# A graph layer's sums stage: one-hot tiles moved from VectorE to GpSimd, node numbers made local by ScalarE, accumulators zeroed in pieces

## The chip, the cores and the metric

The kernel runs on one core of one Trainium2 chip. A core has a matrix engine (TensorE, PE in the rows), a vector engine (VectorE, DVE), an activation engine (ScalarE, ACT), GpSimd (POOL) and SyncE (SP), which here only issues transfers. Each engine runs its own queue of instructions in order, and they meet through semaphores. The metric is the device time of one execution in microseconds (us); the times before are the median of three runs.

## What is computed

The whole program is one layer of a graph network: an edge attention part, a linear attention part and a mixture of experts over 12,500 nodes and 200,000 edges, sorted by target node. The change touches only the sums over the edges of a node:

```
ex = jnp.exp(alpha - amax[dst])                                  # 200000 x 8 heads
denom = jax.ops.segment_sum(ex, dst, num_segments=n)
attn = ex / jnp.maximum(denom[dst], 1e-10)
out = jax.ops.segment_sum(h_src * attn[..., None], dst, num_segments=n)   # 12500 x 256
```

The kernel sums `h_src * ex` (256 columns) and `ex` (8 columns) together, and divides in the next stage.

## The kernel before

Edges lie in 1568 tiles of 128. Four tiles (GT = 4) make a group, 392 groups in all. The nodes lie in 98 windows of 128. `edge_sums` goes through 492 steps (STEPS); a step handles one group against one window, so a group that crosses into the next window comes up in two steps. Tables made in `prepare` give for each step its group (`g_int`), its window (`w_int`) and the first node of that window (`w_node`).

In a step s, four things are made and used, each in a double buffer (index s mod 2):

- `mm` (line 1597, VectorE): four 128x128 one-hot tiles, 1 where an edge's target is the node of that column. One instruction adds the window's first node to the column number `jrow` and compares with `dst`.
- `x[..., 0:C]` (line 1605, VectorE): the group's 4x256 gathered rows `hg` times the weights `ex`.
- `x[..., C:CX]` (line 1620, ScalarE): the weights themselves.
- `p_o` (line 1635, TensorE): four f32 matmuls of 128x128 by 128x264, one for each tile, summed in one of four banks. The records show two passes for each, 8 in a step.

Two steps later VectorE adds `p_o` to the window's accumulator (`add`, line 1590). The whole accumulator, 128 x 25872 numbers, is zeroed ahead of the first step (line 1582).

What sets the order: VectorE's queue is written out by hand as mm(s), x(s), add(s-2). The instructions that write the double buffers of step s wait until the matmuls of step s-2 are done (`o_s`). TensorE waits for mm(s), x(s) and the weights. GpSimd has nothing to do in this stage. SyncE loads the groups from DRAM into a ring of four; a slot is loaded again once x of the group that was in it is done. Loops are rolled in turns of 12 steps; the first 12 steps are written out ahead of the loop.

The tile names in the rows are: `sum_mm`, `sum_x`, `sum_hg`, `sum_dst`, `sum_p_o` of this stage; `acc_acc` the accumulator; `edge_ex` the weights; `all_jrow` the column numbers.

Of the kernel before, what the change touches and what calls it, by code (L numbers as in the profile page):

```python
# [17 lines left out]
ALU = mybir.AluOpType  # L18
ACT = mybir.ActivationFunctionType
AX = mybir.AxisListType  # L20

P = 128
# [5 lines left out]
NW = -(-N // P)  # L28
# [8 lines left out]
GT = 4  # L37
# [13 lines left out]
UE = 4  # L51
# [7 lines left out]
STEPS = -(-(T // GT + NW - 1) // UE) * UE  # L59


def run(eng, count, unroll, body, tail=0, times=1):

    wide = unroll * times
    for s in range(wide):
        body(s, s % unroll, s // unroll)  # L70
    turns = (count - wide - tail) // wide
    with eng.Fori(0, turns) as it:
        for k in range(wide):
            body(it * wide + (wide + k), k % unroll, it * times + (times + k // unroll))
    for s in range((turns + 1) * wide, count):
        body(s, s % unroll, s // unroll)


def since(s, n):

    return not isinstance(s, int) or s >= n
# [59 lines left out]
def prepare(nc, t, r, ph):  # L141
# [13 lines left out]
    with Phase(nc, "prep") as f:  # L155
        x = f.sb("x", [P, L])
# [21 lines left out]
        st = f.sb("st", [P, count])  # L178
        wc = f.sb("wc", [P, count])
        acc = f.ps("acc", [P, 2, 512])  # L180
# [26 lines left out]
        block = f.block()  # L207
# [73 lines left out]
        def _(dve):  # L281
            V = nc.vector
            link = Link(dve, link_s)
# [58 lines left out]
            link(V.tensor_scalar(wc[:, :], st[:, :], float(NW - 1), None, ALU.min))  # L342
            link(V.tensor_copy(ph.g_int[:, :], gs[:, :]))
            link(V.tensor_copy(ph.w_int[:, :], wc[:, :]))
            link(V.tensor_scalar(ph.w_node[:, :], st[:, :], float(P), None, ALU.mult))

        @block.tensor
        def _(pe):
# [1189 lines left out]
def edge_sums(nc, t, r, ph, ex, acc):  # L1538

    with Phase(nc, "sum") as f:  # L1540
        dst = f.sb("dst", [P, T], I32)
        hg = f.sb("hg", [P, R, GT, CX])
        x = f.sb("x", [P, 2, GT, CX])
        mm = f.sb("mm", [P, 2, GT, P])
        start = f.sb("start", [1, T // GT], I32)
        p_o = f.ps("p_o", [P, UE, 512])
        gat = f.sems("gat", R)
        start_in = f.sem("start_in")
        dst_in, landed, x_s, den_s, m_s, o_s, acc_s = (
            f.sem(s) for s in ("dst_in", "landed", "x", "den", "m", "o", "acc"))  # L1550
        block = f.block()
        G = T // GT

        @block.sync
        def _(sp):
            sp.dma_start(start[:, :], t["d_start"][None, :]).then_inc(start_in, 16)
            sp.dma_start(dst[:, :], t["dst_col"]).then_inc(dst_in, 16)
            sp.wait_ge(start_in, 16)

            def land(g, k, turn):  # L1560

                sp.wait_ge(gat[k], turn * 16 + 16)
                sp.sem_inc(landed, 1)  # L1563

            def body(g, k, turn):
                if since(g, LAG):
                    land(g - LAG, (k - LAG) % R, turn - 1 if k < LAG else turn)
                if since(g, R):

                    begin = sp.value_load(start[0:1, bass.ds(g - R + 1, 1)], min_val=1, max_val=STEPS)  # L1570
                    sp.wait_ge(x_s, begin)
                sp.dma_start(hg[:, k, :, :].rearrange("p k c -> p (k c)"),
                             t["d_g"][:, bass.ds(g * (GT * CX), GT * CX)]).then_inc(gat[k], 16)

            run(sp, G, R, body)
            for g in range(G - LAG, G):
                land(g, g % R, g // R)
            sp.wait_ge(dst_in, 16)

        @block.vector  # L1580
        def _(dve):
            nc.vector.memset(acc[:, :, :], 0.0).then_inc(acc_s, 1)
            dve.wait_ge(dst_in, 16)

            def add(s, u):
                w = dve.value_load(ph.w_int[0:1, bass.ds(s, 1)], min_val=0, max_val=NW - 1)
                dve.wait_ge(o_s, s + 1)
                dve.wait_ge(acc_s, s + 1)
                sl = acc[:, bass.ds(w, 1), :].rearrange("p a c -> p (a c)")
                nc.vector.tensor_tensor(sl, sl, p_o[:, u, 0:CX], ALU.add).then_inc(acc_s, 1)  # L1590

            def body(s, u, turn):
                v = u % 2
                g = dve.value_load(ph.g_int[0:1, bass.ds(s, 1)], min_val=0, max_val=G - 1)
                if since(s, 2):
                    dve.wait_ge(o_s, s - 1)
                nc.vector.scalar_tensor_tensor(mm[:, v, :, :], r.jrow[:, None, :].broadcast_to([P, GT, P]),  # L1597
                                               ph.w_node[:, bass.ds(s, 1)],
                                               dst[:, bass.ds(g * GT, GT), None].broadcast_to([P, GT, P]),
                                               ALU.add, ALU.is_equal).then_inc(m_s, 1)  # L1600
                dve.wait_ge(landed, g + 1)
                dve.sem_inc(r.hold, 1)
                eg = ex[:, bass.ds(g * (GT * H), GT * H)].rearrange("p (k h) -> p k h", h=H)
                rows_g = hg[:, bass.ds(g & (R - 1), 1), :, 0:C].rearrange("p a k (h d) -> p (a k) h d", d=D)
                nc.vector.tensor_tensor(x[:, v, :, 0:C].rearrange("p k (h d) -> p k h d", h=H), rows_g,  # L1605
                                        eg[:, :, :, None].broadcast_to([P, GT, H, D]), ALU.mult).then_inc(x_s, 1)
                if since(s, 2):
                    add(s - 2, (u - 2) % UE)

            run(dve, STEPS, UE, body, times=3)  # L1610
            for s in (STEPS - 2, STEPS - 1):
                add(s, s % UE)

        @block.scalar
        def _(act):
            def body(s, u, turn):
                g = act.value_load(ph.g_int[0:1, bass.ds(s, 1)], min_val=0, max_val=G - 1)
                if since(s, 2):
                    act.wait_ge(o_s, s - 1)
                nc.scalar.copy(x[:, u % 2, :, C:CX],  # L1620
                               ex[:, bass.ds(g * (GT * H), GT * H)].rearrange("p (k h) -> p k h", h=H)).then_inc(den_s, 1)

            run(act, STEPS, UE, body, times=3)

        @block.tensor
        def _(pe):
            def body(s, u, turn):
                v = u % 2
                pe.wait_ge(m_s, s + 1)
                pe.wait_ge(den_s, s + 1)  # L1630
                pe.wait_ge(x_s, s + 1)
                if since(s, UE):
                    pe.wait_ge(acc_s, s - UE + 2)
                for k in range(GT):
                    last = nc.tensor.matmul(p_o[:, u, 0:CX], mm[:, v, k, :], x[:, v, k, :],  # L1635
                                            start=(k == 0), stop=(k == GT - 1))
                last.then_inc(o_s, 1)

            run(pe, STEPS, UE, body, times=3)
# [516 lines left out]
```

## Time and profile before

| | before |
|---|---|
| median of 3 runs | 4946.55 us |
| lowest and highest | 4940.29 and 4948.57 us |
| the profiled execution | 4938.23 us |
| its span, first to last instruction | 4936.7 us |
| sums stage, first to last step of VectorE | 2888.8 to 4037.3 us |
| zeroing ahead of it | 21.6 us |

The sums stage is about 1150 us of 4937, and the only stage that the change touches. It is read in the stretch from 2890 to 4037 us from the span's start. The stage after it (`node_update`) is of use for another reason: there GpSimd and VectorE work on SBUF tiles of known size side by side, and alone.

### The profile page before, as it was taken

Reading aid. Unit: us, or ns where it says so; the run is one execution under the profiler, and the core shown is the slowest. Engines: PE = TensorE matmul, PEld = TensorE weight load, DVE = VectorE, ACT = ScalarE, POOL = GpSimd, SP = SyncE. Lnnn points to the kernel's source line nnn. Section 1 sums busy time; section 2 is a strip of 40 time slices with the busy share of each in tenths; the row PEclk is TensorE's granted clock in tenths of the full one; section 3 lists DMA queues with packets and bytes.
Section 4 is the critical chain, followed back from the end, with each engine's and each line's share of the span. In section 5 each row is a group of like instructions: output and inputs, shape, how many; then the busy total and the mean of one; then the engine's idle time right before and its main releaser. Section 6 shows DMA issues by size and latency. Waiting matters only on the chain. (4 is left out here: it accounts for less than half of the span.)

```text
span 4936.7 us, 92173 instructions
## 1 busy us (share of the span) xinstructions
PE 3933.4 (80%) x19772; PEld 2705.5 (55%) x19772; DVE 3885.8 (79%) x8318; ACT 1672.8 (34%) x4609; POOL 2042.9 (41%) x2276
## 2 busy tenths in 40 slices
PE   5999576757787788877787268888888877799999
PEld 4667455534343444434343145666666657688888
DVE  5666577769898988889897989999999999344444
ACT  3444122225565655656565310000000002222222
POOL 3555477767776767676765000000000016122222
PEclk8999787879988988899897579999999985799999
DMA  4555688879898989898988047766655544111111
GB/s 155 196 196 196 222 305 283 279 238 322 288 317 270 324 272 316 284 315 287 308 291 274 9 139 206 209 197 189 183 175 167 163 133 149 63 38 38 38 38 36
DMA packets 449760, 1000.71 MB, mean 203 GB/s; under 512 B 84835, under 2 KB 294047, under 8 KB 449095
## 3 DMA queue, kind: packets, MB, share of 16 engines
q1 hardware_dynamic: 373602, 785.22, 47.5%
q0 software_dynamic: 75312, 212.14, 14.8%
q8 instruction: 96, 1.57, 0.1%
q14 instruction: 186, 1.52, 0.1%
q10 hardware_dynamic: 564, 0.26, 0.0%
HBM read 670.18 MB, written 327.22 MB: 202 GB/s over the span
## 5 line engine op out<-in xcount | busy, mean ns | idle before, releaser
L1195 POOL DMA_INDIRECT edge_ex<-d_h,score_sring x1225 | 1167.1, 953 | 464.5 <-issue 439.9
L1635 PE MATMUL sum_p_o<-sum_x,sum_mm 128*128 128x264 f32 x3936 | 998.5, 397 | 177.5 <-DVE sum_x L1605 158.0
L1635 PEld LDWEIGHTS sum_p_o<-sum_x,sum_mm 128*128 128x128 f32 x3936 | 709.4, 190 | 466.6 <-issue 369.6
L1361 PE MATMUL score_p_hd<-score_hw,score_mt 128*128 128x264 bf16 x4704 | 767.6, 307 | 215.6 <-ACT score_pr L1294 205.6
L1220 DVE TENSOR_TENSOR score_pr<-score_rel,score_p_hd 128x512 f32<-128x512 f32 x980 | 670.1, 684 | 136.1 <-PE score_p_hd L1361 56.6
L1361 PEld LDWEIGHTS score_p_hd<-score_hw,score_mt 128*128 128x128 bf16 x4704 | 435.9, 105 | 520.3 <-issue 254.3
L1288 ACT ACTIVATE score_rel<-score_p_enc 128x512 f32<-128x512 f32 x980 | 585.2, 598 | 198.6 <-PE score_p_enc L1350 194.3
L1744 POOL TENSOR_TENSOR acc_acc<-acc_acc,edge_ex 128x256 f32 (+1 forms) x98 | 78.7, 835 | 1368.8 <-DVE acc_acc L1702 1368.8
L1605 DVE TENSOR_TENSOR sum_x<-sum_hg,edge_ex 128x1024 f32 x492 | 599.5, 1219 | 5.0 <-SPq L1563 2.8
L1227 DVE TENSOR_REDUCE score_red<-score_pr 128x16 f32<-128x528 f32 x784 | 544.9, 695 | 0.0
L1350 PE MATMUL score_p_enc<-score_ew,score_ea 36*128 36x256 bf16 x1960 | 417.2, 297 | 119.4 <-DVE score_mt L1212 56.7
L1620 ACT COPY sum_x<-edge_ex 128x32 f32 x492 | 107.1, 218 | 1064.2 <-PE sum_p_o L1635 1062.3
L1597 DVE SCALAR_TENSOR_TENSOR sum_mm<-all_jrow,edge_w_node,sum_dst 128x512 f32<-128x512 f32 x492 | 369.6, 751 | 44.9 <-issue 28.7
L1960 PE MATMUL ffn_p_f<-ffn_xT,edge_ex 128*128 128x256 f32 x1568 | 349.1, 381 | 15.6 <-DMA ffn_xT<-d_xfT 15.6
L1997 ACT ACTIVATE edge_ex<-ffn_p_f,acc_b 128x256 f32<-128x256 f32 x392 | 185.6, 474 | 483.4 <-PE ffn_p_f L1960 483.4
L1950 PE MATMUL ffn_p_y<-edge_ex 128*128 128x256 f32 x1568 | 346.3, 379 | 0.0
L952 POOL DMA_INDIRECT edge_ex<-d_h,mix_sring x294 | 294.2, 1001 | 107.3 <-issue 86.9
L1960 PEld LDWEIGHTS ffn_p_f<-ffn_xT,edge_ex 128*128 128x128 f32 x1568 | 299.8, 191 | 56.8 <-DMA ffn_xT<-d_xfT 15.6
L1294 ACT COPY score_pr<-score_p_hd 128x16 f32<-128x16 f32 x980 | 182.0, 186 | 430.4 <-DVE score_pr L1220 423.3
L1350 PEld LDWEIGHTS score_p_enc<-score_ew,score_ea 36*128 36x128 bf16 x1960 | 111.6, 96 | 385.0 <-issue 285.7
L1950 PEld LDWEIGHTS ffn_p_y<-edge_ex 128*128 128x128 f32 x1568 | 297.9, 190 | 40.5
L1313 ACT CAST score_dl<-score_dl 128x512 bf16<-128x512 uint8 x490 | 304.8, 622 | 19.9 <-DMA score_dl<-d_loc 18.7
(257 smaller groups left out, 5290.3 us busy)
## 6 DMA issues: line engine op xcount, KB each, us to landing
sum_hg<-d_g SPq DMA_DIRECT2D x392, 528.0 KB, 3.6
d_g<-edge_ex SPq DMA_DIRECT2D x217, 924.0 KB, 12.7
score_hw<-d_hw SPq DMA_DIRECT2D x392, 198.0 KB
score_dl<-d_loc SPq DMA_DIRECT2D x98, 320.0 KB
edge_ex<-d_h,score_sring POOLq DMA_INDIRECT x1225
d_hw<-node_hsp SPq DMA_DIRECT2D x14, 1386.0 KB, 6.7
score_hwx<-d_hw SPq DMA_DIRECT2D x98, 198.0 KB
node_x<-in_x SPq DMA_DIRECT2D x16, 896.0 KB, 5.8
```

What stands on the lines that cost most here:

```text
L1195: nc.gpsimd.indirect_dma_start(hg[:, k, j, :], None, t["d_h"][:, :], bass.IndirectOffsetOnAxis(sring[:, k, j:j + 1], 0)).then_inc(gat[k], 16)
L1220: nc.vector.tensor_tensor(pr[:, v, :, :, 0:D], rel[:, v, :].rearrange("p (k h d) -> p k h d", k=2, d=D), p_hd[:, v, :, H:CX].rearrange("p ...
L1227: nc.vector.tensor_reduce(o[:, u % 2, k * 2 * H:(k + 1) * 2 * H], pr[:, v, :, :, :].rearrange("p k h d -> p (k h) d"), AX.X, ALU.add).then ...
L1288: nc.scalar.activation(rel[:, v, :], p_enc[:, v, :], ACT.Relu).then_inc(rel_s, 1)
L1313: nc.scalar.copy(dl[:, b, o:o + W], dl8[:, b, o:o + W]).then_inc(wide_s, 1)
L1350: last = nc.tensor.matmul(p_enc[:, v, k * C:(k + 1) * C], ea[:, b, o:o + P], ew[:, :], start=True, stop=True)
L1361: last = nc.tensor.matmul(p_hd[:, v, k, 0:CX], mt[:, z, e:e + P], table, start=(part == 0), stop=(part == 2))
L1597: nc.vector.scalar_tensor_tensor(mm[:, v, :, :], r.jrow[:, None, :].broadcast_to([P, GT, P]), ph.w_node[:, bass.ds(s, 1)], dst[:, bass.ds( ...
L1605: nc.vector.tensor_tensor(x[:, v, :, 0:C].rearrange("p k (h d) -> p k h d", h=H), rows_g, eg[:, :, :, None].broadcast_to([P, GT, H, D]), A ...
L1635: last = nc.tensor.matmul(p_o[:, u, 0:CX], mm[:, v, k, :], x[:, v, k, :], start=(k == 0), stop=(k == GT - 1))
L1950: last = nc.tensor.matmul(p_y[:, u, b, :], hT[:, u, j, b * P:(b + 1) * P], q.w2[:, j // FK, j % FK, :], start=(j == 0), stop=(j == J - 1))
L1960: last = nc.tensor.matmul(p_f[:, j % 4, 0:B * P], q.w1[:, j // FK, k, (j % FK) * P:(j % FK + 1) * P], xT[:, u, k, :], start=(k == 0), stop ...
```

## The change

- `w_node` holds minus the window's first node.
- ScalarE makes `local` = dst - first node (128x4) for each step, ahead of its copy of the weights, and waits once at the start for `dst` to have landed.
- GpSimd makes the four tiles of `mm`, one instruction each, by comparing `jrow` with one column of `local`. It waits for `local` of the step, and for the matmuls of step s-2.
- VectorE's queue becomes x(s), add(s-2). TensorE waits for the same three things as before, of which mm now comes from GpSimd.
- The accumulator is zeroed in one piece of 14 windows ahead of the first step, and in 12 pieces of 7 windows, one behind x in each of steps 0 to 11; an add waits for the piece it needs.

```
-            link(V.tensor_scalar(ph.w_node[:, :], st[:, :], float(P), None, ALU.mult))
+            link(V.tensor_scalar(ph.w_node[:, :], st[:, :], float(-P), None, ALU.mult))
...
+        local = f.sb("local", [P, 2, GT])
...
         @block.vector
         def _(dve):
-            nc.vector.memset(acc[:, :, :], 0.0).then_inc(acc_s, 1)
-            dve.wait_ge(dst_in, 16)
+            HEAD, PART = 14, 7
+            PARTS = (NW - HEAD) // PART
+            nc.vector.memset(acc[:, 0:HEAD, :], 0.0).then_inc(zero_s, 1)
 
             def add(s, u):
+                dve.wait_ge(zero_s, 1 + min(s + 1, PARTS) if isinstance(s, int) else 1 + PARTS)
                 w = dve.value_load(ph.w_int[0:1, bass.ds(s, 1)], min_val=0, max_val=NW - 1)
                 dve.wait_ge(o_s, s + 1)
-                dve.wait_ge(acc_s, s + 1)
+                if since(s, 1):
+                    dve.wait_ge(acc_s, s)
...
-                nc.vector.scalar_tensor_tensor(mm[:, v, :, :], r.jrow[:, None, :].broadcast_to([P, GT, P]),
-                                               ph.w_node[:, bass.ds(s, 1)],
-                                               dst[:, bass.ds(g * GT, GT), None].broadcast_to([P, GT, P]),
-                                               ALU.add, ALU.is_equal).then_inc(m_s, 1)
...
+                if isinstance(s, int) and s < PARTS:
+                    a = HEAD + PART * s
+                    nc.vector.memset(acc[:, a:a + PART, :], 0.0).then_inc(zero_s, 1)
                 if since(s, 2):
                     add(s - 2, (u - 2) % UE)
...
+                nc.scalar.activation(local[:, u % 2, :], dst[:, bass.ds(g * GT, GT)], ACT.Identity,
+                                     bias=ph.w_node[:, bass.ds(s, 1)]).then_inc(local_s, 1)
                 nc.scalar.copy(x[:, u % 2, :, C:CX],
                                ex[:, bass.ds(g * (GT * H), GT * H)].rearrange("p (k h) -> p k h", h=H)).then_inc(den_s, 1)
 
+            act.wait_ge(dst_in, 16)
             run(act, STEPS, UE, body, times=3)
+
+        @block.gpsimd
+        def _(pool):
+            def body(s, u, turn):
+                v = u % 2
+                pool.wait_ge(local_s, s + 1)
+                pool.sem_inc(r.pool_hold, 1)
+                if since(s, 2):
+                    pool.wait_ge(o_s, s - 1)
+                    pool.sem_inc(r.pool_hold, 1)
+                for k in range(GT):
+                    last = nc.gpsimd.tensor_scalar(mm[:, v, k, :], r.jrow[:, :], local[:, v, k:k + 1], None, ALU.is_equal)
+                last.then_inc(m_s, 1)
+
+            run(pool, STEPS, UE, body, times=3)
...
                 if since(s, UE):
-                    pe.wait_ge(acc_s, s - UE + 2)
+                    pe.wait_ge(acc_s, s - UE + 1)
```

VectorE's queue, step 2 of the sums stage, before (edge_g_int and edge_w_int are the tables that give group and window):

```order
L1594 TENSOR_LOAD edge_g_int
L1594 ISA x2
L1597 ISA
L1597 SCALAR_TENSOR_TENSOR sum_mm<-all_jrow,edge_w_node,sum_dst 128x512
L1601 REGISTER_ALU
L1605 REGISTER_ALU
L1605 ISA
L1605 TENSOR_TENSOR sum_x<-sum_hg,edge_ex 128x4x256
L1586 TENSOR_LOAD edge_w_int
L1586 ISA x2
L1590 ISA
L1590 TENSOR_TENSOR acc_acc<-acc_acc,sum_p_o 128x264
```

The same place in the changed kernel:

```order
L1598 TENSOR_LOAD edge_g_int
L1598 ISA x2
L1601 REGISTER_ALU
L1605 REGISTER_ALU
L1605 ISA
L1605 TENSOR_TENSOR sum_x<-sum_hg,edge_ex 128x4x256
L1609 MEMSET acc_acc 128x1848
L1589 TENSOR_LOAD edge_w_int
L1589 ISA x2
L1594 ISA
L1594 TENSOR_TENSOR acc_acc<-acc_acc,sum_p_o 128x264
```

The one-hot instruction is gone from VectorE, and a zeroing piece stands between x and add in the first 12 steps; from step 12 on that row is missing too.

GpSimd's queue at the start of the sums stage, changed kernel (before, it went from the scores stage, L1195, straight to the next stage, L1744):

```order
L1195 DMA edge_ex<-d_h,score_sring 128x264 x7
L72 REGISTER_ALU
L72 COMPARE_AND_BRANCH
L109 UNCONDITIONAL_BRANCH
L1631 UNCONDITIONAL_BRANCH
L1641 ISA
L1641 TENSOR_SCALAR sum_mm<-all_jrow,sum_local 128x128 x48
L72 UNCONDITIONAL_BRANCH
```

The 48 are the four tiles of the 12 steps ahead of the loop; the loop goes on with four a step.

## Rows read from the trace of the kernel before

**Rows 1.** Stages by window: engine busy us, granted clock, DMA share, GB/s.

```profile
core 0: us, PE busy (x) PEld busy (x) DVE busy (x) ACT busy (x) POOL busy (x), PEclk, DMA share, GB/s
2860.00:2900.00 40.00, 9.82 (x30) 7.14 (x29) 29.76 (x12) 2.12 (x9) 0.00 (x0) 0.54 0.32 102
2900.00:3100.00 200.00, 163.53 (x648) 116.02 (x646) 181.77 (x243) 17.63 (x81) 0.00 (x0) 1.00 0.71 208
...
3500.00:3700.00 200.00, 176.34 (x697) 125.30 (x698) 193.94 (x262) 19.16 (x88) 0.00 (x0) 1.00 0.59 176
```

**Rows 2.** Groups of instructions: count, busy us, mean ns, idle before, releasers.

```profile
L1605 DVE TENSOR_TENSOR sum_x<-sum_hg,edge_ex 128x1024 f32 x492 | 599.5, 1219 | 5.0 <-SPq L1563 2.8 <-issue 1.3
L1597 DVE SCALAR_TENSOR_TENSOR sum_mm<-all_jrow,edge_w_node,sum_dst 128x512 f32<-128x512 f32 x492 | 369.6, 751 | 44.9 <-issue 28.7 <-PE sum_p_o L1635 3.0
L1590 DVE TENSOR_TENSOR acc_acc<-acc_acc,sum_p_o 128x264 f32 x492 | 207.7, 422 | 1.6 <-PE sum_p_o L1635 1.4 <-DVE acc_acc L1590 0.2
```

**Rows 3.** Timeline of one step: start, us, engine, line, operation [idle before].

```profile
3233.60 2.02 PE L1635 MATMUL sum_p_o<-sum_x,sum_mm 128*128 128x264 f32 x8 [0.32 <-DVE sum_x L1605]
3233.70 0.75 DVE L1597 SCALAR_TENSOR_TENSOR sum_mm<-all_jrow,edge_w_node,sum_dst 128x512 f32<-128x512 f32 x1
3234.37 1.22 DVE L1605 TENSOR_TENSOR sum_x<-sum_hg,edge_ex 128x1024 f32 x1
3235.51 0.42 DVE L1590 TENSOR_TENSOR acc_acc<-acc_acc,sum_p_o 128x264 f32 x1
3235.74 0.22 ACT L1620 COPY sum_x<-edge_ex 128x32 f32 x1 [2.12 <-PE sum_p_o L1635]
...
3235.84 2.02 PE L1635 MATMUL sum_p_o<-sum_x,sum_mm 128*128 128x264 f32 x8 [0.23 <-DVE sum_x L1605]
3236.42 0.75 DVE L1597 SCALAR_TENSOR_TENSOR sum_mm<-all_jrow,edge_w_node,sum_dst 128x512 f32<-128x512 f32 x1 [0.49 <-issue]
```

**Rows 4.** Line 1597 alone: duration min/median/max, first and last start.

```profile
L1597 DVE SCALAR_TENSOR_TENSOR sum_mm<-all_jrow,edge_w_node,sum_dst x492: 628/752/754, 2888.8 to 4033.0; 128x512 f32<-128x512 f32 x164
```

**Rows 5.** Waits between 2895 and 4035 us: total, times, longest.

```profile
ACT sum_x L1620 <- PE sum_p_o L1635: 1031.5, 489, 2.8
...
PE sum_p_o L1635 <- DVE sum_x L1605: 128.2, 422, 1.0
```

**Rows 6.** Timeline of the stage's start.

```profile
2864.97 49.76 SPq L1572 DMA_DIRECT2D sum_hg<-d_g  x13
2867.28 21.62 DVE L1582 MEMSET acc_acc<- 128x25872 f32 x1 [11.73 <-issue]
...
2890.72 8.47 PE L1635 MATMUL sum_p_o<-sum_x,sum_mm 128*128 128x264 f32 x24 [29.58 <-DVE sum_x L1605]
...
2912.85 0.75 DVE L1597 SCALAR_TENSOR_TENSOR sum_mm<-all_jrow,edge_w_node,sum_dst 128x512 f32<-128x512 f32 x1
```

**Rows 7.** Groups of GpSimd in other stages.

```profile
L564 POOL TENSOR_TENSOR node_xb<-node_x,node_off 128x256 f32<-128x256 f32 x98 | 71.0, 724 | 0.0
...
L408 POOL TENSOR_TENSOR node_x_tmp<-node_x_mv,all_power 128x7 f32<-128x7 f32 x14 | 2.9, 206 | 5.4 <-DVE node_x_mv L402 5.4
...
L550 POOL MEMSET all_power<- 128x7 f32 x1 | 0.1, 103 | 0.0
```

**Rows 8.** Timelines of the next stage: GpSimd's add and VectorE's product, alone.

```profile
4038.89 2.44 DVE L1702 TENSOR_TENSOR acc_acc<-acc_acc,upd_den 128x256 f32<-128x256 f32 x7
...
4045.53 3.44 POOL L1744 TENSOR_TENSOR acc_acc<-acc_acc,edge_ex 128x256 f32<-128x256 f32 x5
```

**Rows 9.** The same two side by side, from two narrow windows of the timeline.

```profile
4052.91 1.76 POOL L1744 TENSOR_TENSOR acc_acc<-acc_acc,edge_ex 128x256 f32<-128x256 f32 x2
4053.15 1.80 DVE L1702 TENSOR_TENSOR acc_acc<-acc_acc,upd_den 128x256 f32<-128x256 f32 x2
...
4053.77 1.76 POOL L1744 TENSOR_TENSOR acc_acc<-acc_acc,edge_ex 128x256 f32<-128x256 f32 x2
4054.01 0.94 DVE L1702 TENSOR_TENSOR acc_acc<-acc_acc,upd_den 128x256 f32<-128x256 f32 x1
```

More of the change, by code:

```diff
@@ L1548, in edge_sums @@
         start_in = f.sem("start_in")
-        dst_in, landed, x_s, den_s, m_s, o_s, acc_s = (
-            f.sem(s) for s in ("dst_in", "landed", "x", "den", "m", "o", "acc"))
+        dst_in, landed, x_s, den_s, m_s, o_s, acc_s, zero_s, local_s = (
+            f.sem(s) for s in ("dst_in", "landed", "x", "den", "m", "o", "acc", "zero", "local"))
         block = f.block()
```

## The prediction, written before the changed kernel ran

> **What bounds the kernel now.** I read the stages first, then the groups, then one step of the timeline. In the sums stage VectorE is busy 194 of 200 us, TensorE 176, ScalarE 19 and GpSimd not at all [rows 1]: the stage runs at VectorE's pace. The three VectorE instructions of a step take 0.75, 1.22 and 0.42 us [rows 2], and since each starts a little before the last one's end, a step has a cadence of 0.67 + 1.14 + 0.44 = 2.25 us by their starts [rows 3]. The first and the last one-hot instruction start at 2888.8 and 4033.0 us [rows 4]. Without the slow start, from step 10 at 2912.85 [rows 6] to step 491, the mean is (4033.0 - 2912.85) / 481 = 2.33 us; the extra 0.08 are stops such as the 0.49 us marked issue [rows 3]. The waits agree: TensorE waits for x on VectorE, in 422 of the steps, and ScalarE waits for TensorE only because its double buffer is full [rows 5].
>
> TensorE's own floor: 8 records in 2.02 us, the last of which is 0.386 us long, so they start (2.02 - 0.386) / 7 = 0.233 us apart, and 8 of them take 1.87 us. If VectorE no longer sets the pace, no step goes under 1.87. That is the most to be had: 0.46 us in each of some 480 steps, 220 us.
>
> **The change part by part.**
>
> VectorE loses 0.75 us a step. Left are x and add, 1.14 + 0.44 = 1.58 us a step, under TensorE's 1.87. VectorE is no bound by itself.
>
> ScalarE gains one 128x4 instruction; the nearest row is its copy of 128x32, 0.22 us [rows 3]. With it ScalarE is busy under 0.5 us a step. It counts only in GpSimd's start: TensorE's matmuls of step s-2 end, ScalarE starts 0.12 us after (3233.60 + 2.02 to 3235.74 [rows 3]), takes 0.22, and GpSimd starts some 0.15 later, at 0.49 us.
>
> GpSimd gets four one-input instructions of 128 elements a step. The trace has none. With two inputs, 7 elements take 0.206 us and 256 take 0.724 [rows 7]: 2.08 ns an element, and 128 would take 0.46. Writing 7 elements without an input takes 0.103. The upper bound is thus 0.46. For the lower I take the 0.103 and half of 2.08 ns for 121 more elements, since one of the two reads is gone: 0.23. A fixed part halfway between the one without an input and the one with two (0.155), and half the slope (0.126), give **t = 0.28 us**, which I take. It is an estimate, 4t = 1.12 us a step, and the weakest number here.
>
> Are these four beside VectorE's x, or do they exclude it? This decides the sum. In the next stage, VectorE's product of two SBUF tiles, alone, has a cadence of 2.44 / 7 = 0.35 us; GpSimd's add beside another kind of VectorE work has 3.44 / 5 = 0.69 [rows 8]. Side by side, both start every 0.86 us: GpSimd at 4052.91 and 4053.77, VectorE at 4053.15 and 4054.01 [rows 9]. They take turns. One after the other would be 1.04, so 0.18 us (an instruction's start) overlaps and the rest doesn't. x is such a product of two SBUF tiles, of 1024 elements. I take it that it takes turns with the one-hot instructions as well. [...]
>
> The step then is a loop over two steps, since the buffers are double. From the end E of the matmuls of s-2: 0.12 until x(s) starts, which has asked before GpSimd (0.12 against 0.49); 1.22 for x; less 0.18 of overlap; 4t for the tiles; 0.22 to TensorE (the idle that x leaves before a matmul is 0.23 to 0.32 [rows 3]); 2.02 for the matmuls. 2T = 0.12 + 1.22 - 0.18 + 1.12 + 0.22 + 2.02 = 4.52, **T = 2.26 us**. By turns alone: 1.22 + 1.12 - 0.18 = 2.16, less than that. The stops of 0.49 us fall on VectorE, which is then idle over 0.6 us a step, and are covered. So a step goes from 2.33 to 2.26, and 480 steps give 0.07 x 480 = **34 us**.
>
> With t at 0.23, T = (3.40 + 0.92) / 2 = 2.16 and the gain 82 us; at 0.46, T = 2.62 and the loss 139 us. Even is 4t = 1.26, t = 0.315: the forecast is close to it. The Trainium skill (GPSIMD Engine Reference, Elementwise) gives 769 ns for 512 elements at best, which makes an estimate of 0.19 us for 128; with it alone T would be 2.08 and the gain 120 us, and no run here shows it yet.
>
> The zeroing: 21.62 us for 25872 elements [rows 6] is 0.84 ns each. The head, 3696 elements, takes 3.1 us, each of the 12 pieces 1.54. Before, step 0 starts at 2888.8. After, x(0) can start at 2867.3 + 3.1 = 2870.4 if its rows have landed; they are issued from 2864.97, and the zeroing hid that until now, so up to a few us late is possible. In steps 0 to 9 VectorE then needs 1.58 + 1.54 = 3.1 us a step, ten of them 31 us. TensorE's clock was 0.54 in this stretch [rows 1], that is mostly its lower level of 1.2 GHz after it had done nothing for 30 us, and the first 24 records took 8.47 us where 3 x 1.87 would do; I leave 1.5 us for it. Step 10 starts at 2870.4 + 31 + 1.5 = 2903 against 2912.85 before: **9 us** gained, 4 to 12 by the two doubts.
>
> TensorE's wait on the accumulator is renumbered only, `w_node` is negative at no cost, and two more semaphores are cleared at the end by SyncE: nothing. The transfers keep up: 0.71 of the DMA engines' time at most [rows 1], and a stage 3% shorter makes that 0.73.
>
> The sum against the profiled execution: 4938.2 - 34 - 9 = 4895. The median of the runs is 8.3 us above that execution, so 4903 us, 0.9% less.
>
> **The rivals.**
>
> *No turns* (the one-input instruction does not exclude x). Then GpSimd starts at 0.49: 2T = 0.49 + 1.12 + 0.22 + 2.02 = 3.85, T = 1.93, and 0.40 x 480 + 9 = 201 us gained: 4745 us. For it: no row has a one-input GpSimd instruction. Against it: the turns of rows 9, which I see no reason to tie to GpSimd's second input.
>
> *x comes between the tiles* (slower). Turns go by who asks first. The fourth tile asks at E + 0.12 + 1.22 - 0.18 + 3t = E + 1.16 + 3t; x(s+1) asks 0.12 after the next end, which comes at least 1.87 after E, so at 1.99, and in the even rhythm at 2.38. If x(s+1) asks first, the last tile of s, for which TensorE waits, stands behind a whole x: 1.22 - 0.18 = 1.04 us more in the loop of two steps. 2T = 4.52 + 1.04, T = 2.78, and 0.45 x 480 - 9 = 207 us lost: 5154 us. It can begin from t = 0.28 (1.16 + 3t = 1.99) after two steps close together, and must from t = 0.41. For it: TensorE does two steps back to back whenever both are ready, which makes just that short distance, and the even rhythm has nothing that restores it. Against it: at 0.28 or less it doesn't occur.
>
> *The tiles are only slow*, t from 0.33 to 0.46 in the even rhythm: T = 2.36 to 2.62, a loss of 5 to 130 us, at its middle 5010 us.
>
> **How the numbers follow.** Forecast with t from 0.2 to 0.31: 0.40. Within 0.2% (about what a measurement of this kernel can tell from no change), t of 0.31 to 0.33: 0.08. Slow tiles: 0.12. x between the tiles: 0.25. No turns: 0.15. Faster 0.40 + 0.15 = 0.55, same 0.08, slower 0.37. The predicted time is that of the likeliest, 4903; its own range is 4825 to 4950. The range of all goes from 4750, which leaves out half of the rival without turns, to 5170, which takes in most of the rival with x between the tiles.
>
> **What would show each step.** In the changed kernel's profile: the mean duration of the GpSimd one-hot instruction, about 280 ns where nothing blocks it; x longer than 1.22 us, or GpSimd's first tile of a step starting only after x's end (turns); TensorE's wait put down to GpSimd instead of x; the distance of TensorE's steps, 2.26 even, or 1.9 and 3.7 in alternation (x between the tiles), or 1.9 (no turns); and in the start, step 10 of x at about 2903 us. I am wrong if the one-input instruction costs much over 0.3 us, or if turns don't bind it.

## The result, and the profile after

| | before | changed |
|---|---|---|
| median of this comparison's runs | 4947.34 us | 5381.17 us |
| the profiled execution | 4938.23 us | 5296.66 us |
| its span | 4936.7 us | 5295.4 us |
| sums stage, first to last matmul record | 2890.7 to 4036.7 us | 2887.1 to 4395.6 us |
| mean distance of its 492 steps | 2.33 us | 3.07 us |

The changed kernel is slower: the ratio is 1.0723, 95% interval 1.0706 to 1.0741. Two of its four runs (5452 and 5465 us) were disturbed ones and raise the median; the ratio leaves them out. The sums stage alone is 362 us longer, and the span 359. The prediction was 4903 us, range 4750 to 5170: the sign and the range are both wrong.

A step's mean distance is worked out everywhere as the last less the first start of TensorE's matmuls, by 491. Here it is (4395.6 - 2887.1) / 491 = 3.07.

The groups of the changed kernel's page (count, busy us, mean ns, idle before, releasers), which answer to [rows 2]:

```profile
L1641 POOL TENSOR_SCALAR sum_mm<-all_jrow,sum_local 128x128 f32<-128x128 f32 x1968 | 1506.1, 786 | 200.3 <-ACT sum_local L1623 200.3
...
L1656 PE MATMUL sum_p_o<-sum_x,sum_mm 128*128 128x264 f32 x3936 | 1013.2, 401 | 510.5 <-POOL sum_mm L1641 510.5
...
L1605 DVE TENSOR_TENSOR sum_x<-sum_hg,edge_ex 128x1024 f32 x492 | 649.2, 1319 | 677.9 <-PE sum_p_o L1656 671.8
```

GpSimd's 1968 instructions take 786 ns in the mean, where 280 were forecast. x went from 1219 to 1319 ns. TensorE waits 510.5 us for GpSimd's tiles. One stretch of 200 us, as [rows 1]:

```profile
core 0: us, PE busy (x) PEld busy (x) DVE busy (x) ACT busy (x) POOL busy (x), PEclk, DMA share, GB/s
3300.00:3500.00 200.00, 134.26 (x526) 94.19 (x524) 108.31 (x132) 26.71 (x132) 200.00 (x264) 1.00 0.49 147
```

GpSimd is busy 200.00 of 200 us; it sets the pace. VectorE has 108. One step of the timeline, as [rows 3]:

```profile
3402.28 1.35 DVE L1605 TENSOR_TENSOR sum_x<-sum_hg,edge_ex 128x1024 f32 x1 [1.36 <-PE sum_p_o L1656]
3402.84 1.63 PEld L1656 LDWEIGHTS sum_p_o<-sum_x,sum_mm 128*128 128x128 f32 x8 [1.42 <-POOL sum_mm L1641]
3402.84 2.05 PE L1656 MATMUL sum_p_o<-sum_x,sum_mm 128*128 128x264 f32 x8 [1.00 <-POOL sum_mm L1641]
3403.55 0.42 DVE L1594 TENSOR_TENSOR acc_acc<-acc_acc,sum_p_o 128x264 f32 x1
...
3405.04 0.30 ACT L1623 ACTIVATE sum_local<-sum_dst,edge_w_node 128x4 f32 x1 [2.65 <-PE sum_p_o L1656]
...
3405.89 1.63 PEld L1656 LDWEIGHTS sum_p_o<-sum_x,sum_mm 128*128 128x128 f32 x8 [1.42 <-POOL sum_mm L1641]
3405.89 2.05 PE L1656 MATMUL sum_p_o<-sum_x,sum_mm 128*128 128x264 f32 x8 [1.00 <-POOL sum_mm L1641]
```

TensorE starts every 3.05 us. In narrow windows of the same place GpSimd's tiles start at 3401.61, 3402.19, 3402.77, 4 x 0.58 apart if nothing is in the way; but the one of 3402.77 falls on x (3402.28 to 3403.63), ends 0.47 after x does, and the next starts only at 3404.08. So a step is three distances of 0.58 and one of 1.31: 3.05. Of this, 2.32 is GpSimd's own work and 0.73 is x in its way.

The line of the tiles by itself (duration least, median, longest; first and last start):

```profile
L1641 POOL TENSOR_SCALAR sum_mm<-all_jrow,sum_local x1968: 597/601/3023, 2881.2 to 4393.2; 128x128 f32<-128x128 f32 x197
```

An undisturbed tile takes 0.60 us, 0.58 from start to start. The long ones are one in each step: 492 of the 1968 last over 0.70 us. The turns aren't strict: the tile that was already running (3402.19 to 3402.79) went on beside x and kept its 0.60 us, and x took 1.35 in place of 1.22.

### The profile page after: what moved, and what is told of

Read it like the earlier page. It is cut to its first block and busy times, and to the rows that moved or that the text cites. A ratio compares the mean times of both kernels' runs of the same rounds, so it can differ in the third digit from the quotient of the medians.

```text
span 5295.4 us, 95779 instructions
## 1 busy us (share of the span) xinstructions
PE 3959.4 (75%) x19772; PEld 2710.5 (51%) x19772; DVE 3608.2 (68%) x7838; ACT 1766.6 (33%) x5101; POOL 3551.9 (67%) x4244
## 5 line engine op out<-in xcount | busy, mean ns | idle before, releaser
L1641 POOL TENSOR_SCALAR sum_mm<-all_jrow,sum_local 128x128 f32<-128x128 f32 x1968 | 1506.1, 786 | 200.3 <-ACT sum_local L1623 200.3
L1195 POOL DMA_INDIRECT edge_ex<-d_h,score_sring x1225 | 1169.7, 955 | 474.8 <-issue 450.9
L1656 PE MATMUL sum_p_o<-sum_x,sum_mm 128*128 128x264 f32 x3936 | 1013.2, 401 | 510.5 <-POOL sum_mm L1641 510.5
L1605 DVE TENSOR_TENSOR sum_x<-sum_hg,edge_ex 128x1024 f32 x492 | 649.2, 1319 | 677.9 <-PE sum_p_o L1656 671.8
L1623 ACT ACTIVATE sum_local<-sum_dst,edge_w_node 128x4 f32 x492 | 146.2, 297 | 1318.4 <-PE sum_p_o L1656 1310.1
L1999 POOL TENSOR_TENSOR ffn_o<-ffn_o,acc_acc 128x256 f32<-128x256 f32 x98 | 75.4, 789 | 544.7 <-DVE ffn_o L2051 544.7
```

What stands on the lines that cost most here:

```text
L1195: nc.gpsimd.indirect_dma_start(hg[:, k, j, :], None, t["d_h"][:, :], bass.IndirectOffsetOnAxis(sring[:, k, j:j + 1], 0)).then_inc(gat[k], 16)
L1641: last = nc.gpsimd.tensor_scalar(mm[:, v, k, :], r.jrow[:, :], local[:, v, k:k + 1], None, ALU.is_equal)
```

## The experiments

Theory after the result: two causes, the size of a tile (0.58 and not 0.28 us) and the turns with x (0.73 us a step). Rival: the loop through the double buffer, with ScalarE's detour in it, holds the step back, and GpSimd's busy time is only a sign of it. Ratios are to the kernel before, with 95% intervals.

**The pieces alone** (the kernel before; the accumulator is zeroed in the changed kernel's pieces, behind x on VectorE):

```
-            nc.vector.memset(acc[:, :, :], 0.0).then_inc(acc_s, 1)
+            nc.vector.memset(acc[:, 0:HEAD, :], 0.0).then_inc(zero_s, 1)
...
+                if isinstance(s, int) and s < PARTS:
+                    nc.vector.memset(acc[:, a:a + PART, :], 0.0).then_inc(zero_s, 1)
```

> The kernel before with the zeroing in pieces alone; the one-hot tiles stay on VectorE. Theory (VectorE is the bound of the kernel before, so a zeroing piece of 1.6 us in a step is work on the path, and only the time in which VectorE would wait for the first rows to land is hidden): the 21.6 us of zeroing are spent anyway, and 5 us of waiting for the rows come in front; within 6 us of the kernel before, 0 to 0.12% slower. Rival (what the prediction reckoned for the start, 9 us gained): 4938 us.

Measured: 4943.38 us, ratio 1.000 (0.999 to 1.001). Nothing is gained. TensorE starts 19 us earlier (2871.6) and ends 3 us earlier (4033.6). Of both, 5 us belong to the stages ahead, since the zeroing itself starts at 2862.16 and not at 2867.28; counted from there the stage ends 2 us later. The stage's start:

```profile
2868.84 0.75 DVE L1601 SCALAR_TENSOR_TENSOR sum_mm<-all_jrow,edge_w_node,sum_dst 128x512 f32<-128x512 f32 x1 [3.54 <-DMA sum_dst<-in_dst_col]
2870.23 1.23 DVE L1609 TENSOR_TENSOR sum_x<-sum_hg,edge_ex 128x1024 f32 x1 [0.64 <-SPq L1563]
...
2871.79 1.60 DVE L1613 MEMSET acc_acc<- 128x1848 f32 x1 [0.33 <-issue]
...
2875.39 1.60 DVE L1613 MEMSET acc_acc<- 128x1848 f32 x1 [0.34 <-issue]
```

VectorE waits 3.54 us for `dst` and 0.64 for x's rows, which the long zeroing used to hide. Each piece costs 1.60 us and 0.33 ahead of it, so twelve cost 23 us, more than the 21.6 of the whole, and the head's 3.1 come on top.

**Turns taken away** (the changed kernel; x multiplies with a constant tile of ones in PSUM in place of the weights in SBUF, so the numerators are left unweighted):

```
-                eg = ex[:, bass.ds(g * (GT * H), GT * H)].rearrange("p (k h) -> p k h", h=H)
+                eg = p_w[:, :].rearrange("p (k h) -> p k h", h=H)
```

> The changed kernel, in which x takes its second factor from a constant PSUM tile of ones and not from SBUF, so that VectorE's product of a step reads SBUF once; the weights are left out of x. Theory (a tile costs GpSimd 0.58 us by itself, and x keeps GpSimd waiting another 0.73 us a step): GpSimd's tile 0.60 us with no long one among four; a step 0.49 + 4 x 0.58 + 0.1 + 2.05 over two, that is 2.45 us instead of 3.05; some 290 us less than the changed kernel, 60 us more than before. Rival (the 0.58 us is itself drawn out by VectorE, and a tile alone is near the predicted 0.28): a tile of 0.3 us, a step of 1.95 us, some 190 us less than before. Second rival (turns don't matter, GpSimd's long instruction has another cause): no change, 5300 us.

Measured: 5068.49 us, ratio 1.0264 (1.0246 to 1.0282), step 2.62.

```profile
L1644 POOL TENSOR_SCALAR sum_mm<-all_jrow,sum_local x1968: 590/600/611, 2875.2 to 4163.6; 128x128 f32<-128x128 f32 x197
```

Of 1968 tiles the longest now takes 611 ns, where it was 3023, and x is back at 1221 ns. 0.45 us of the step's 0.74 were the turns. This is the rule of the Trainium skill (SBUF — State Buffer, Who interferes with whom), that a VectorE instruction with two SBUF inputs contends with a GpSimd instruction that reads SBUF; here the trace agrees, for a GpSimd instruction with one input, 1.31 against 0.58 us from start to start. What is left, 2.62, is the loop: GpSimd idles 144 us for `local`. It had been expected at 2.45, with GpSimd starting 0.49 us after the matmuls' end. Where it waits for `local`, it starts 0.74 after: 0.15 until ScalarE starts, 0.30 for `local`, 0.29 to the first tile. With 4 x 0.58 and 2.05 for the matmuls that is 2.6 us a step.

**The price of a tile by its form** (on the version without turns, with other GpSimd instructions in place of the comparisons, so one-hot tiles are mostly not made): first a comparison with a column of `local`, one with the constant 5.0, an addition of a column, a comparison of 64 columns; then a subtraction of two tiles, an addition of a constant, a copy, a fill.

> As e2 (no second SBUF input in x, weights left out), with four different instructions in place of the four equal tiles, each on its own line: the tile as it is; the same against the number 5.0 instead of a pointer scalar; an addition instead of the comparison; the tile with 64 columns. The tiles are no one-hot tiles then, so the sums are left out. If a fixed part is the cost: all near 0.58, the 64 columns over 0.5. If the pointer scalar is: the second at 0.45 or less. If the comparison is: the third at 0.45 or less. If the columns are: 64 of them at 0.35 or less.

> As e2, with four other instructions of 128 columns: jrow minus the node number as a product of two tensors (one broadcast), jrow plus 5.0, a copy of jrow, a fill with zero. The sums are left out. By the rows of before, two tensors cost 0.206 us for 7 columns and 0.724 for 256, so the first is expected at 0.46 us. If the scalar form is slow by itself: jrow plus 5.0 at 0.55 and the copy well under it, 0.3 or less. If every GpSimd instruction of 128 columns with an input is slow: all three over 0.4 us. The fill at 0.1 to 0.25 us.

One stretch of 200 us of each (each was executed once; the instructions' times are what is read here):

```profile
L1649 POOL TENSOR_SCALAR sum_mm<-all_jrow,sum_local 128x128 f32<-128x128 f32 x78 | 47.7, 611 | 5.7
L1647 POOL TENSOR_SCALAR sum_mm<-all_jrow,sum_local 128x128 f32<-128x128 f32 x78 | 46.9, 601 | 23.6 <-ACT sum_local L1627 23.6
L1648 POOL TENSOR_SCALAR sum_mm<-all_jrow 128x128 f32<-128x128 f32 x78 | 41.1, 526 | 5.3
L1650 POOL TENSOR_SCALAR sum_mm<-all_jrow,sum_local 128x64 f32<-128x64 f32 x77 | 34.3, 445 | 0.0
```

```profile
L1644 POOL TENSOR_SCALAR sum_mm<-all_jrow 128x128 f32<-128x128 f32 x93 | 49.6, 534 | 6.3
...
L1643 POOL TENSOR_TENSOR sum_mm<-all_jrow,sum_local 128x128 f32<-128x128 f32 x92 | 36.9, 401 | 63.4 <-ACT sum_local L1626 63.4
...
L1645 POOL COPY sum_mm<-all_jrow 128x128 f32<-128x128 f32 x93 | 27.1, 291 | 4.1
L1646 POOL MEMSET sum_mm<- 128x128 f32 x93 | 19.1, 205 | 0.0
```

The form with a scalar is dear whatever it computes: 526 to 611 ns, against 401 with two tensors, 291 for a copy, 205 for a fill. A column from a tile costs 75 ns over a constant. From 64 to 128 columns it is 156 ns more, 2.44 ns a column on a fixed 0.29 us. So none of the four causes that were asked for is the cause by itself: a constant in place of the column wasn't at 0.45 or less, nor was the addition, and half the columns cost 0.45 and neither over 0.5 nor under 0.35.

**Two tiles in place of four** (the changed kernel; the other two stay zero, so half the edges' sums are left out):

```
-                for k in range(GT):
+                for k in range(GT // 2):
```

> The changed kernel with only two of the four tiles made by GpSimd; the other two stay zero, so half of the edges are left out of the sums. Theory (a tile costs 0.58 us, and x, which asks first, keeps GpSimd waiting): GpSimd's work is 1.16 + 0.73 = 1.9 us a step, no longer the bound; the loop of two steps is 0.1 to x, 1.25 of x, 2 x 0.58, 0.05, and 2.1 of matmuls: 4.7, a step of 2.35 us, about the kernel before, 4950 us. Rival (turns matter only where GpSimd is full): a step of 2.05 us, TensorE's floor, 4810 us.

Measured: 4979.94 us, ratio 1.0092 (1.0069 to 1.0115), step 2.45, where 2.35 was expected. GpSimd still has one x in its way in most steps (its mean is 985 ns, its least 590), and waits 202 us for `local`. Even half the tiles on GpSimd is slower than all of them on VectorE.

**Three buffers in place of two**, for the changed kernel, the kernel before, and the version without turns (unweighted again):

```
-        x = f.sb("x", [P, 2, GT, CX])
-        mm = f.sb("mm", [P, 2, GT, P])
+        x = f.sb("x", [P, DEEP, GT, CX])
+        mm = f.sb("mm", [P, DEEP, GT, P])
...
-                    pool.wait_ge(o_s, s - 1)
+                    pool.wait_ge(o_s, s - DEEP + 1)
```

> The changed kernel with three buffers instead of two for x, the one-hot tiles and local (a step waits for the matmuls three steps back). Theory (GpSimd is full: 4 x 0.58 of tiles and 0.73 kept waiting by x): no change, a step of 3.05 us, 5300 us. Rival (the loop of two steps through the double buffer, which the prediction's sum was built on, is the bound): a third buffer takes a third off the loop, a step of 2.4 us, 4980 us.

> The kernel before with three buffers. Theory (VectorE's 2.25 us of work are the bound, and the loop through the double buffer is just below it at 2.24, as v_act2 showed): 0.08 us a step of stops may be hidden, at most 2.28 instead of 2.33: 0 to 25 us less. Rival (VectorE's queue itself needs 2.24 us a step, whatever its work): no change at all.

> e2 (x without a second SBUF input, weights left out) with three buffers. Theory: with turns and loop both gone GpSimd's own four tiles are left, 4 x 0.58 = 2.32 us a step and at most 0.05 between, instead of 2.62: 4930 to 4950 us, no better than the kernel before. Rival (a further wait, such as the landing of the rows): 2.5 us or more, over 5000 us.

Measured: the changed kernel 5321.96 us, ratio 1.0775 (1.0756 to 1.0795); the kernel before 4936.47 us, 0.9998 (0.9989 to 1.0008); without turns 4932.09 us, 0.9986 (0.9975 to 0.9997). So the loop isn't what holds the changed kernel: the rival falls. A step of it takes 3.15 us and not less than 3.07. Without turns and without the loop GpSimd runs through:

```profile
3239.22 7.26 POOL L1645 TENSOR_SCALAR sum_mm<-all_jrow,sum_local 128x128 f32<-128x128 f32 x12
...
3240.74 2.05 PE L1660 MATMUL sum_p_o<-sum_x,sum_mm 128*128 128x264 f32 x8 [0.27 <-POOL sum_mm L1645]
...
3243.06 2.05 PE L1660 MATMUL sum_p_o<-sum_x,sum_mm 128*128 128x264 f32 x8 [0.27 <-POOL sum_mm L1645]
```

2.32 us a step, 4 x 0.58. GpSimd's tiles by themselves are as slow as the whole of VectorE's old queue.

**Half the tiles to ScalarE** (the kernel before; VectorE makes two tiles, ScalarE two, as relu(1 - |column - local|), which is exact for whole numbers), then with the zeroing on GpSimd, then with three buffers too:

```
+                for k in range(NA):
+                    last = nc.scalar.activation(dist[:, v, k, :], r.jrow[:, :], ACT.Abs, bias=local[:, v, k:k + 1])
...
+                nc.scalar.activation(mm[:, v, ND:GT, :], dist[:, v, :, :], ACT.Relu, bias=1.0, scale=-1.0).then_inc(ma_s, 1)
```

> The kernel before with two of four tiles made by ScalarE instead (distance of the column from the node number, then 1 minus it, cut at 0), and two left on VectorE; nothing on GpSimd, zeroing as before. Theory (what failed is the engine chosen, not the idea of taking tiles off VectorE): VectorE 1.14 + 0.44 + 0.40 = 1.98 us a step and its stops of 0.08, TensorE's floor 2.04 (two steps back to back were seen in 4.08 us), ScalarE 1.5 us; a step of 2.08 us instead of 2.33, 4825 us. Rival (ScalarE's chain of three dependent instructions takes the place of VectorE): a step of 2.3 us or more, 4940 us.

> As v_act2, with the accumulator zeroed by GpSimd in 14 pieces. GpSimd's fill of 128 columns took 0.205 us, and of 7 columns 0.103, so 25872 columns take about 21 us, beside VectorE. VectorE starts at the landing of the rows, some 15 us earlier, and has no zeroing: 15 us less than v_act2, 4810 us. Rival (fills exclude VectorE's two-input instructions): the start gains nothing, as v_act2.

> v_act2_zero with three buffers. v_act2 took 0.27 us of work off VectorE and nothing off the step: mm(s) starts 0.55 us after the matmuls of s-2 end, and 0.55 + 0.42 + 1.22 + 0.26 + 2.02 = 4.47 over two steps is 2.24 us. Theory (the loop through the double buffer is the bound there): the step falls to VectorE's 1.98 plus stops or TensorE's 2.04, 2.08 us, and the time to 4800 us, 2.7% less than before. Rival (VectorE's queue needs 2.24 us a step for its loads of registers): no change, 4929 us.

Measured: 4936.38 us, 1.0006 (0.9995 to 1.0016); 4928.85 us, 0.9982 (0.9970 to 0.9994); 4935.00 us, 0.9988 (0.9979 to 0.9997). Nearly nothing, where 4825, 4810 and 4800 us had been expected, although VectorE's one-hot instruction went from 751 to 484 ns. The kernel before with the zeroing alone on GpSimd:

> The kernel before with the accumulator zeroed by GpSimd in 14 pieces, nothing else changed. If fills don't take turns with VectorE: the first x at the landing of the rows, about 8 us after the stage's start instead of 22, 15 us less, 4931 us (0.3%). If they do: VectorE's first steps are drawn out by 21 us in all and nothing is gained. With e1_pieces, which gained nothing on VectorE, it tells whether the start can be shortened at all.

Measured: 4930.70 us, 0.9988 (0.9975 to 1.0001), which can't be told from no change. What holds the step now? In the version with three buffers, the waits from 2895 to 3930 us (total, times, longest) show it:

```profile
DVE sum_mm L1610 <- issue: 150.9, 435, 0.8
PE sum_p_o L1659 <- DVE sum_x L1618: 143.1, 437, 1.0
```

TensorE waits for VectorE, and VectorE waits for nothing that the profile sees, 0.35 us in nearly each step, ahead of the one-hot instruction: "issue". What stands in its queue there is the read of the step's group from a table, and ahead of the add that of the window. The kernel before, the rows of its queue (DVEq):

```profile
L1594 DVEq FUSED_REGOPS  x932: 57/190/190, 2868.9 to 4032.5; - x187
L1594 DVEq TENSOR_LOAD <-edge_g_int x492: 299/301/327, 2868.6 to 4032.2; - x164
...
L1586 DVEq TENSOR_LOAD <-edge_w_int x492: 300/305/319, 2895.2 to 4035.4; - x164
```

A read takes 0.30 us, with 0.19 of arithmetic behind it. New theory: VectorE's queue needs about as long for a step as its engine seemed to need, 2.25 us. Three kernels test it from three sides.

**One read more** (the kernel before):

```
                 g = dve.value_load(ph.g_int[0:1, bass.ds(s, 1)], min_val=0, max_val=G - 1)
+                dve.value_load(ph.g_int[0:1, bass.ds(s, 1)], min_val=0, max_val=G - 1)
```

> The kernel before with one more number read from the group table by VectorE in each step of the sums stage, and not used. Theory (the queue of VectorE needs about as long for a step as its engine does, 2.0 to 2.3 us): the read's 0.3 to 0.5 us come on top nearly whole, the mean step goes from 2.33 to 2.65 to 2.85, and the time is 150 to 250 us more, 5090 to 5190 us. Rival (the queue has a slack of half a microsecond or more behind 2.25 us of engine work): the step stays 2.33 to 2.4 and the time is 4940 to 4970 us.

Measured: 5236.09 us, ratio 1.0599 (1.0579 to 1.0618), step (4335.0 - 2894.8) / 491 = 2.93. A read that nobody uses costs 0.60 us in every step, more than the 0.3 to 0.5 that were expected: in the queue it goes from 3233.75 to the next row at 3234.38, 0.30 + 0.19 + 0.02 us in its rows and the rest between them.

**One read less** (the kernel before with the zeroing on GpSimd; `prepare` writes group * 128 + window of the step before last into one table):

```
-                g = dve.value_load(ph.g_int[0:1, bass.ds(s, 1)], min_val=0, max_val=G - 1)
+                gw = dve.value_load(ph.w_int[0:1, bass.ds(s, 1)], min_val=0, max_val=G * P - 1)
+                g = nc.s_assert_within(gw >> 7, 0, G - 1, ...)
...
-                w = dve.value_load(ph.w_int[0:1, bass.ds(s, 1)], min_val=0, max_val=NW - 1)
+                w = nc.s_assert_within(gw & (P - 1), 0, NW - 1, ...)
```

> The kernel before with the zeroing on GpSimd and one number read a step instead of two; the four one-hot tiles stay on VectorE. Theory (both bounds are near each other: engine work of 2.25 us a step and the queue's about as much): the stops marked issue go, 0.08 us of a step of 2.33, so 20 to 40 us less, 4900 to 4915 us, and not more, since the engine work stays at 2.25. Rival (the queue is no bound): 4930 us, as with two reads.

Measured: 4896.62 us, ratio 0.9920 (0.9905 to 0.9935), step 2.28. The group of the one-hot instruction, from 2890 to 4040 us:

```profile
L1606 DVE SCALAR_TENSOR_TENSOR sum_mm<-all_jrow,edge_w_node,sum_dst 128x512 f32<-128x512 f32 x481 | 360.6, 750 | 4.7 <-issue 0.6
```

Its idle for issue was 28.7 us [rows 2] and is 0.6. Against the kernel that has only the zeroing on GpSimd (4930.70 us) the read is worth 0.7%.

The rows of the queue say it more directly. In the kernel before, the last queue row ahead of the one-hot instruction starts at 3231.33 and, one step on, at 3233.57: 2.24 us. The 14 rows between them follow one another with at most 0.08 us from the end of one to the start of the next, so the queue is full. Half of all its steps take 2.24 us or less. The engine's three instructions need less, as one step with one read shows:

```profile
3241.05 0.42 DVE L1598 TENSOR_TENSOR acc_acc<-acc_acc,sum_p_o 128x264 f32 x1
...
3241.39 0.75 DVE L1606 SCALAR_TENSOR_TENSOR sum_mm<-all_jrow,edge_w_node,sum_dst 128x512 f32<-128x512 f32 x1
3242.05 1.22 DVE L1614 TENSOR_TENSOR sum_x<-sum_hg,edge_ex 128x1024 f32 x1
3243.19 0.42 DVE L1598 TENSOR_TENSOR acc_acc<-acc_acc,sum_p_o 128x264 f32 x1
```

From add to add it is 2.14 us. The one-hot instruction starts 0.34 after the add, where it was 0.44 in the kernel before. So 2.24 was the queue's time for a step, and the engine's is 0.10 less.

**Both together**: one read, two tiles on ScalarE, three buffers, zeroing on GpSimd.

> Two of the four one-hot tiles by ScalarE, three buffers, the zeroing on GpSimd, as in v_act2_deep; and VectorE reads one number a step from its tables, group * 128 + window, and takes both out of it, where it read two. Theory (VectorE's queue is the hidden bound): v_act2_deep has 1.98 us of engine work a step on VectorE and yet a step of 2.27, with 0.28 us of idle marked issue ahead of the one-hot instruction, and a read of a number takes 0.30 + 0.19 us in the queue. With one read less that idle goes and the step falls to TensorE's floor, 2.04 to 2.10 us: some 480 x 0.19 = 90 us less, 4845 us, ratio about 0.98. Rival (the queue has slack and the idle comes from something else, a semaphore's way or the matmuls): the step stays 2.25 to 2.27 and the time 4935 us.

Measured: **4826.81 us, ratio 0.9776 (0.9757 to 0.9796)**, faster than both kernels, with every output computed; the mean step is 2.14. Against the same kernel with two reads (4935.00 us) only the read is new. Whether the third buffer is needed for it wasn't run. Where nothing stops it, a step takes 1.87:

```profile
3239.80 6.66 PE L1660 MATMUL sum_p_o<-sum_x,sum_mm 128*128 128x264 f32 x28
...
3240.70 0.48 DVE L1611 SCALAR_TENSOR_TENSOR sum_mm<-all_jrow,edge_w_node,sum_dst 128x256 f32<-128x256 f32 x1
...
3242.57 0.48 DVE L1611 SCALAR_TENSOR_TENSOR sum_mm<-all_jrow,edge_w_node,sum_dst 128x256 f32<-128x256 f32 x1
```

A new wait stands in for the old (waits from 2895 to 3930 us):

```profile
DVE sum_x L1619 <- SPq L1571: 107.8, 163, 1.3
```

x waits for the landing of its rows. Before, that was 2.8 us [rows 2].

**Four loads under way instead of three**:

```
+    LAG = 3
```

> v_packed, and SyncE waits for a group's landing three loads behind its issue instead of two, so that up to four loads are under way instead of three. In v_packed x now waits 108 us in 163 of the steps for the landing of its rows, where it waited 1.3 us before. Theory (the depth of the loads in flight holds them back): the wait for landings halves or goes, some 50 to 100 us less than v_packed, 4730 to 4780 us. Rival (a slot comes free only after x of its group, so the fourth load in flight seldom exists, and the announcement of a landing comes one load later): no gain, or a loss of up to 100 us, 4830 to 4930 us.

Measured: 4857.51 us, ratio 0.9811 (0.9791 to 0.9831), step 2.19. It had been expected at 4730 to 4780 us. The wait for landings falls to 58.5 us, but idle for issue appears ahead of x (48.7 us), and the whole is no faster. What holds the loads stays open.

## Why the prediction was wrong, point by point

**"t = 0.28 us, which I take."** This step failed, and most of the loss hangs on it: the term 4t = 1.12 us measured 2.32. t is 0.58 from start to start (0.60 alone). Even the bound of 0.46 was no bound: it came from an instruction with two tensors, on the belief that one input less can't cost more. The form with a scalar costs more: 601 against 401 ns. The Trainium skill's 769 ns for 512 elements (GPSIMD Engine Reference, Elementwise), from which the estimate of 0.19 was made, is farther off still; the measurement decides. By the prediction's own loop, t = 0.58 gives (3.40 + 2.32) / 2 = 2.86 us, 250 us lost.

**"They take turns."** Right, and shown by taking x's second SBUF input away: no tile over 611 ns is left. The overlap was mis-sized: 0.18 by rows 9, and 1.22 + 2.32 - 3.05 = 0.49 here.

**The loop of two steps as the larger of the two bounds.** It was at t = 0.28 (2.26 against 2.16). At t = 0.58 turns give 1.22 + 2.32 - 0.18 = 3.36, over the loop's 2.86, and the better answer: GpSimd is full, and three buffers bring nothing. The loop counts only where GpSimd isn't full: without turns (2.62 with two buffers, against 2.36 with three) and with two tiles (2.45).

**The rival "x between the tiles"** (5154 us) had the right sign. Its place wasn't the one found: x falls on the first tile of a step, at 3402.77, not on the last. It costs 0.73 there, since GpSimd has no slack at all. At t = 0.58 its sum would be 3.38 against 3.05 measured. "The tiles are only slow" ended at 0.46 and so at 2.62.

**ScalarE's detour, 0.22 us, GpSimd at 0.49 after the matmuls' end.** 0.30 (297 ns in the mean), and 0.74 where GpSimd waits for it, as in the kernel without turns. In the changed kernel it is hidden behind a full GpSimd.

**The zeroing in pieces, 9 us gained.** Nothing (ratio 1.000). In the kernel with the pieces alone, the terms that failed are 4 us of waits for loads that the whole memset had hidden and 0.33 us ahead of each piece; the gain at the start was paid back in the first ten steps, about 4 us each. In the changed kernel x of step 10 starts at 2918.19, where 2903 was forecast. The stage began 6.5 us later there than in the kernel before, since the head's zeroing starts at 2873.75. Of the rest, x(0) starts 8.6 us after the head does and not 3.1, and the next ten steps take VectorE 3.6 us each and not 3.1, 0.33 of it ahead of each piece.

**"VectorE is no bound by itself", 1.58 us a step.** True of its engine. But in the kernel before, the pace of 2.25 us was laid to VectorE's work, and it was its queue's: 2.24 with two reads a step, 2.14 for the engine with one. The 0.08 us of stops were written off as covered. They are the queue's too. The stop of 0.49 us in [rows 3] is the turn of the rolled loop, whose compare and branch stand in the queue at 3235.15; 39 of the steps from the 20th on have one, and take 2.75 us in the mean. Moving work off VectorE alone, to any engine, could gain next to nothing: v_act2_deep, 4935.00 us. In the changed kernel both reads are still there, but the rows of one step end 2.05 us after they begin (3404.93 to 3406.98), 2.51 with a turn of the loop, and the queue then stands idle. By this count it would have kept just below the forecast's 2.26 at t = 0.28; that wasn't run by itself.

**TensorE's floor of 1.87 us.** Right: 28 records in 6.66 us are (6.66 - 0.386) / 27 x 8 = 1.86, and the steps at 3240.70 and 3242.57 are 1.87 apart.

**The transfers keep up.** In the changed kernel they do, at 0.49 of the DMA engines' time. At a step of 2.14 they don't: 108 us of waits. The second set of forms, with 1.43 us of GpSimd's work a step and no turns, is the nearest to the rival without turns: its sum would be (0.49 + 1.43 + 0.22 + 2.02) / 2 = 2.08, and the one execution has 2.28 and 4894.59 us, with 123 us of waits for landings. So cheaper tiles alone might not have met 4745 us either.

## What to carry to other kernels

Don't bound the price of an instruction by another form of it: on GpSimd the form with a scalar was dearer than the one with two tensors, and only a run of that very form would have told. Ask what an engine's queue needs for a turn of the loop, and not its busy time alone: small "issue" stops on an engine that looks 97% busy can mean that its queue is the bound, and here one table read less was worth more than any move of work. And before work goes to an idle engine, multiply its price there by its count: 4 x 0.58 was already the whole step.

## What the runs showed of the hardware that was not expected

- GpSimd, 128 x 128 f32: comparison or addition with a column 601 and 611 ns, with a constant 526 and 534, subtraction of two tensors 401, copy 291, fill 205.
- A read of a number from SBUF into VectorE's queue, with its range check, costs 0.60 us a step where the queue is the bound (2.33 to 2.93), of which its rows show 0.30 + 0.19 + 0.02 and the rest is between them. In the kernel before, the queue's rows for a step fill 2.24 us without a gap over 0.08, where the engine's three instructions need 2.14.
- The turn of the rolled loop (a compare and a branch) costs VectorE about half a microsecond where its queue is the bound: 39 steps of 2.75 us in the mean, where half of all steps take 2.24 or less.
- A tile on GpSimd that meets a VectorE product of two SBUF tiles is 1.31 instead of 0.58 us from start to start, and x is longer by 0.1 (with three buffers the tile is still long, and x is 1.23); with one of x's inputs in PSUM both effects are gone.
- ScalarE makes a 128 x 128 one-hot tile from two instructions, 394 ns for the distance and 417 for the relu of two tiles at once, about 0.6 us a tile, beside VectorE's x and with no lengthening of it (1222 ns).
